# Pairwise field products with the K blocks stationary, and the sum over e on TensorE with a selecting operand

### What does this kernel compute?

```python
e = stack([tbl_f[ids[:, f]] for f in range(32)], axis=1)      # 512 x 32 x 64
# every pair i < j of the 32 fields: 496 pairs, each with a 64x64 block of its own
z = einsum('bpe,fpe,bpf->bp', e[:, i], kernel, e[:, j])       # 512 x 496
h = concatenate([z, dense_ctx], axis=1)                       # 512 x 512
h = maximum(h @ W_top1 + b_top1, 0)                           # 512 x 512
h = maximum(h @ W_top2 + b_top2, 0)                           # 512 x 256
y = h @ W_top3                                                # 512 x 1
```

### What does the change do?

The products come out transposed. The K block is now stationary and 64 columns of `x_turned` (the samples) move, so `prod` has e on the partitions and samples on the free axis, and the multiply takes `x_turned` in place of `x_nat`. The sum over e is then over partitions: TensorE multiplies `prod` by `select_sb`, a matrix of zeros with one column of ones for each half of the partitions. A window of 32 columns of it sets which two rows of a 32-row part of `z` the sum is added to; three slots at a time for the first 186 slots (192 columns), one at a time for the last 62. `z` comes out already turned, so its tiles need no turning. The sums of ScalarE, GpSimd and VectorE go; all turns share one PSUM bank; the bias and the dense features of layer 1 are one matmul; w1 is loaded in two parts.

```diff
-OWN_EARLY, OWN_AFTER, LAST_CUT = 2, 4, 3
+OWN = [(8, 0, 4), (15, 4, 4)]
+SUM_LAG = 2
+Z_TILES = 4
+FIRST_TILES = Z_TILES - 1
+FIRST_SLOTS = FIRST_TILES * P // 2
+Q = 32
...
+def z_place(slot):
+
+    if slot < FIRST_SLOTS:
+        group, tile = divmod(slot, FIRST_TILES)
+    else:
+        group, tile = slot - FIRST_SLOTS, FIRST_TILES
+    return tile, Q * (group % 4), 2 * (group // 4)
+
+
+def unit_sums(u):
+
+    sums, start, end = [], FIRST_SLOT[u], FIRST_SLOT[u + 1]
+    for first in range(0, FIRST_SLOTS, FIRST_TILES):
+        if start < first + FIRST_TILES <= end:
+            sums.append((first, FIRST_TILES))
+    return sums + [(slot, 1) for slot in range(max(start, FIRST_SLOTS), end)]
...
+    steps, turned = [("turn", 0)], 1
     for u, (k, g, n) in enumerate(UNITS):
...
+        while turned <= (2 * (g + n) - 1 if k is None else k):
+            steps.append(("turn", turned))
             turned += 1
...
+        if u > SUM_LAG:
+            steps.append(("sum", u - SUM_LAG - 1))
+        steps += [("products", u), ("multiply", u)]
+    return steps + [("sum", NU - 3), ("sum", NU - 2), ("layer1", 0), ("sum", NU - 1), ("bias", 2), ("first tiles",), ("layer1", 1)]
...
         def _(pool):
...
-            for u in FOLDED:
...
         def _(act):
...
-                if step[0] == "sum" and ACT_SLOTS[step[1]]:
...
+            act.wait_ge(z_first_done, 4)
+            nc.scalar.activation(z_t[:, 0:FIRST_TILES, :], z_first_ps.rearrange("p (t b) -> p t b", b=B),
+                                 ACT.Copy).then_inc(z_first_out, 1)
...
         def _(dve):
...
-                            x_nat[:, g:g + n, :].unsqueeze(1).to_broadcast([P, 2, n, E]),
+                            x_turned[:, g:g + n, :].unsqueeze(1).to_broadcast([P, 2, n, E]),
                             ALU.mult).then_inc(prod_done, 1)
-                if step[0] == "sum" and step in DVE_SUMS:
...
-                if step[0] == "folded":
...
         def _(pe):
             def turn(step):
...
+                k = step[1]
+                if k:
+                    pe.wait_ge(turned_out, k)
+                pe.wait_ge(gathered[k], 16)
...
                     pe.wait_ge(turned_out, turns_out(("turn", k)))
-                    for c in range(2):
-                        cols = slice((FIRST_SLOT[u] + c * n) * E, (FIRST_SLOT[u] + (c + 1) * n) * E)
-                        for r in range(2):
-                            last = tile(r, c, at, 0, n * E, k, cols)
+                    for m in range(n):
+                        for r, c in ((0, 0), (1, 1), (0, 1), (1, 0)):
+                            at_k = (FIRST_SLOT[u] + c * n + m) * E
+                            last = tile(r, c, at, m * B, (m + 1) * B, k, slice(at_k, at_k + E))
...
-                return nc.tensor.matmul(ring[out, at + r, start:stop], x_turned[rows, k, :], k_sb[rows, cols],
+                return nc.tensor.matmul(ring[out, at + r, start:stop], k_sb[rows, cols], x_turned[rows, k, :],
                                         start=True, stop=True)
...
+            def sums(u):
+
+                if u == 0:
+                    pe.wait_ge(select_in, 16)
+                if FIRST_SLOT[u + 1] > FIRST_SLOTS:
+                    pe.wait_ge(turned_out, STAGES)
+                pe.wait_ge(prod_done, mults(u))
+                for slot, n in unit_sums(u):
+                    tile, part, row = z_place(slot)
+                    out = z_last_ps if tile == FIRST_TILES else z_first_ps
...
+                    last = nc.tensor.matmul(out[part:part + Q, :], select_sb[:, Q - 2 - row:2 * Q - 2 - row],
+                                            prod[:, slot:slot + n, :].rearrange("p s b -> p (s b)"),
+                                            start=row == 0, stop=done)
...
+            def layer1_first():
+
+                pe.wait_ge(w1_in, 16 * W1_DMAS)
+                pe.wait_ge(z_first_out, 1)
                 for half in range(2):
+                    cols = slice(half * HALF1, (half + 1) * HALF1)
+                    nc.tensor.matmul(h1_first_ps[half * B:(half + 1) * B, :], dense_sb[:, :], w1_dense_sb[:, cols],
+                                     start=True, stop=False)
+                for t in range(FIRST_TILES):
...
```

More of the change, by code:

```diff
@@ L68, in make_units @@
         units += [(k, g, min(PER_BANK, k - g)) for g in range(0, k, PER_BANK)]
[L69 to L72, removed]
+        units += [(None, m, n) for after, m, n in OWN if after == k]
+    (k, g, n), own = units[-2:]
+    return units[:-2] + [own, (k, g, n // 2 + 1), (k, g + n // 2 + 1, n // 2)]
 def unit_slots(unit):
@@ L92 @@
 assert CHUNK_AT[-1] == SLOTS * E
-FOLDED = [u for u in range(NU) if POOL_SLOTS[u]]
+def z_place(slot):
[10 more added lines that the diff above has]
+    return sums + [(slot, 1) for slot in range(max(start, FIRST_SLOTS), end)]
@@ L97, in make_steps @@
 def make_steps():
-    steps = [("turn", 0), ("turn", 1)]
-    turned = 2
+    steps, turned = [("turn", 0)], 1
     for u, (k, g, n) in enumerate(UNITS):
[L104 to L107, removed]
+        while turned <= (2 * (g + n) - 1 if k is None else k):
+            steps.append(("turn", turned))
             turned += 1
[L109 to L117, removed]
@@ L118, in make_steps @@
-    steps += [("folded", u) for u in FOLDED if ("folded", u) not in steps]
-    return steps + [("sum", NU - 1), ("bias", 2), ("tile", Z_TILES - 1), ("first tiles",), ("layer1", Z_TILES - 1)]
+        if u > SUM_LAG:
+            steps.append(("sum", u - SUM_LAG - 1))
+        steps += [("products", u), ("multiply", u)]
+    return steps + [("sum", NU - 3), ("sum", NU - 2), ("layer1", 0), ("sum", NU - 1), ("bias", 2), ("first tiles",), ("layer1", 1)]
 STEPS = make_steps()
-TURNS = [s for s in STEPS if s[0] in ("turn", "tile")]
@@ L124, with build @@
-DVE_SUMS = [s for s in STEPS if s[0] == "folded" or (s[0] == "sum" and (
-    ACT_SLOTS[s[1]] + POOL_SLOTS[s[1]] < len(unit_slots(UNITS[s[1]]))))]
-def build(nc, ids, table, kblocks, dense, w1, b1, w2, b2, w3, ident, halves_of, fold, y):
+TURNS = [s for s in STEPS if s[0] == "turn"]
+FIRST_UNIT = min(u for u in range(NU) if FIRST_SLOT[u + 1] >= FIRST_SLOTS)
+def build(nc, ids, table, kblocks, dense, select, w1, w1_dense, w2, b2, w3, ident, halves_of, fold, y):
     with ExitStack() as ctx:
@@ L145, in build @@
         prod = sb("prod", [P, SLOTS, E])
-        z = sb("z", [P, Z_TILES * TILE])
+        select_sb = sb("select_sb", [P, 2 * Q - 2])
         z_t = sb("z_t", [P, Z_TILES, B])
@@ L150, in build @@
         w3_sb = sb("w3_sb", [P, P])
-        b1_sb = sb("b1_sb", [2, HALF1])
+        dense_sb = sb("dense_sb", [DENSE + 1, B])
+        w1_dense_sb = sb("w1_dense_sb", [DENSE + 1, D1])
         b2_sb = sb("b2_sb", [N2, P])
@@ L162, in build @@
         turn_ps = ps("turn_ps", [P, BANK])
-        h1_ps = ps("h1_ps", [P, BANK])
-        h1_first_ps = h1_ps[:, 0:HALF1]
+        z_ps = ps("z_ps", [P, BANK])
+        z_first_ps = z_ps[:, 0:FIRST_TILES * B]
+        z_last_ps = turn_ps[:, 0:B]
+        h1_first_ps = z_ps[:, 0:HALF1]
         free, freed_next = 2 * (NU % RING), 2 * ((NU + 1) % RING)
@@ L176, in build @@
         k_in = [sem(f"k_in{n}") for n in range(len(CHUNKS))]
-        bias1_in = sem("bias1_in")
+        select_in = sem("select_in")
+        w1_in = sem("w1_in")
         tower_in = sem("tower_in")
@@ L182, in build @@
         prod_done = sem("prod_done")
[L183 to L186, removed]
+        z_first_done = sem("z_first_done")
+        z_first_out = sem("z_first_out")
+        z_last_done = sem("z_last_done")
+        z_last_out = sem("z_last_out")
         h1_first_done = sem("h1_first_done")
@@ L197, in build @@
         block = ctx.enter_context(nc.Block())
-        TOWER_DMAS = 7
+        W1_DMAS, TOWER_DMAS = 3, 5 + N2
         def turns_out(step):
             return TURNS.index(step) + 1
-        def turn_buf(step):
-            return (h1_ps if step[0] == "turn" and step[1] % 2 else turn_ps)[:, 0:B]
         def mults(u):
             return u + 1 + sum(k is None for k, _, _ in UNITS[:u + 1])
[L213 to L218, removed]
         @block.sync
@@ L229, in _ @@
                 load_k(n)
-            sp.dma_start(b1_sb[:, :], b1).then_inc(bias1_in, 16)
-            sp.dma_start(halves_sb[:, :], halves_of).then_inc(bias1_in, 16)
+            sp.dma_start(select_sb[:, :], select).then_inc(select_in, 16)
             for n in range(3, len(CHUNKS)):
                 load_k(n)
-            sp.dma_start(w1_sb[:, :, :], w1).then_inc(tower_in, 16)
-            sp.dma_start(z[:, SLOTS:], dense).then_inc(tower_in, 16)
+            sp.dma_start(dense_sb[:, :], dense).then_inc(w1_in, 16)
+            sp.dma_start(w1_dense_sb[:, :], w1_dense).then_inc(w1_in, 16)
+            sp.dma_start(w1_sb[:, 0:FIRST_TILES, :], w1[:, 0:FIRST_TILES, :]).then_inc(w1_in, 16)
+            sp.dma_start(w1_sb[:, FIRST_TILES, :], w1[:, FIRST_TILES, :]).then_inc(tower_in, 16)
```

(95 more changed lines are left out.)

### Where does the old version spend its time?

The page is one execution under the profiler, slowest core; times in us unless marked ns, Lnnn a source line. Parts: engine busy times, 40 slices in busy tenths (PEclk is TensorE's granted clock), DMA queues, the critical chain, the costliest instruction groups (busy, mean ns, idle before and its releaser), DMA issues.

```text
span 62.3 us, 1086 instructions; the slowest of 8 cores (56.7 to 62.3 us)
## 1 busy us (share of the span) xinstructions
PE 39.0 (63%) x342; PEld 18.5 (30%) x342; DVE 30.6 (49%) x66; ACT 22.9 (37%) x161; POOL 33.4 (54%) x64
## 2 busy tenths in 40 slices
PE   0000003067991599999457596896809799999950
PEld 0000002044741134213233032211207255489910
DVE  0000000002389526567295999999999993011130
ACT  5300001011510113196239498255997964200000
POOL 1288882753577572667999334897268960000000
PEclk9999999999999955558999999999999755555555
DMA  0579999999999999999999950000000000000000
GB/s 0 54 146 272 252 245 332 284 278 350 324 358 324 343 307 316 332 322 326 336 317 307 353 209 26 0 0 5 0 0 11 0 0 0 0 0 11 0 0 0
DMA packets 4004, 10.49 MB, mean 168 GB/s; under 512 B 1048, under 2 KB 1310, under 8 KB 3870
## 3 DMA queue, kind: packets, MB, share of 16 engines
q1 hardware_dynamic: 3486, 9.89, 50.7%
q0 software_dynamic: 512, 0.53, 3.8%
HBM read 10.41 MB, written 0.00 MB: 167 GB/s over the span
## 4 chain that ended last, share of the span: by engine, by line
DMA 25%; DVE 22%; PE 18%; POOL 12%; SPq 11%; issue 6%; ACT 2%; POOLq 0%
DMA k_sb<-kblocks 25%; DVE prod L310 14%; SPq L224 8%; POOL prod L270 6%; POOL x_nat L261 5%; PE h_ps L401 4%; DVE z L319 4%; PE ring L451 3%; PE ring L426 3%; DVE z L324 2%; ACT prod L284 2%; PE ring L413 2%; PE h_ps L393 2%; PE ring L388 2%; PE turn_ps L352 1%
## 5 line engine op out<-in xcount | busy, mean ns | idle before, releaser
L310 DVE TENSOR_TENSOR prod<-ring,x_nat 128x1024 f32<-128x1024 f32 (+7 forms) x23 | 19.4, 846 | 20.5 <-PE ring L388 20.4
L388 PE MATMUL ring<-k_sb,x_turned 64*64 64x512 f32 (+7 forms) x216 | 22.9, 509 | 2.7 <-DVE prod L310 2.0
L261 POOL DMA_INDIRECT x_nat<-table,row_sb x16 | 15.4, 965 | 8.8 <-DMA k_sb<-kblocks 6.0
L284 ACT ACTIVATE prod<-prod 128x64 f32<-128x64 f32 x70 | 16.9, 243 | 4.2 <-DVE prod L310 4.1
L270 POOL TENSOR_TENSOR prod<-prod 128x64 f32<-128x64 f32 (+13 forms) x28 | 14.7, 536 | 5.9 <-DVE prod L310 4.8
L284 ACT ACTIVATION_READ_ACCUMULATOR prod<-prod 128x1 f32 x70 | 13.1, 187 | 0.0
L352 PE MATMUL turn_ps<-ident_sb,x_nat 128*64 128x64 f32 x32 | 3.4, 298 | 12.4 <-DMA x_nat<-table,row_sb 12.3
L388 PEld LDWEIGHTS ring<-k_sb,x_turned 64*64 64x64 f32 x216 | 6.8, 151 | 9.1 <-DVE prod L310 6.4
L319 DVE TENSOR_REDUCE z<-prod 128x2 f32<-128x128 f32 (+7 forms) x19 | 8.1, 426 | 0.0
L279 ACT ACTIVATE x_turned<-turn_ps 128x64 f32<-128x64 f32 x8 | 1.8, 222 | 15.0 <-PE turn_ps L352 15.0
L352 PEld LDWEIGHTS turn_ps<-ident_sb,x_nat 128*64 128x64 f32 x32 | 2.2, 178 | 16.0 <-issue 15.9
(11 more groups left out here) (23 smaller groups left out, 14.2 us busy)
## 6 DMA issues: line engine op xcount, KB each, us to landing
k_sb<-kblocks SPq DMA_DIRECT2D x14, 512.0 KB, 13.9
w_sb<-w SPq DMA_DIRECT2D x1, 1024.0 KB
k_sb<-kblocks SPq DMA_DIRECT2D x3, 256.0 KB, 5.0
w_sb<-w SPq DMA_DIRECT2D x1, 512.0 KB
x_nat<-table,row_sb POOLq DMA_INDIRECT x16, 6.8
ident_sb<-ident SPq DMA_DIRECT2D x1, 64.0 KB, 2.9
w_sb<-w SPq DMA_DIRECT2D x2, 32.0 KB
fold_sb<-fold SPq DMA_DIRECT2D x1, 32.0 KB
```

Source lines behind the costliest of these rows:

```text
L261: pool.indirect_dma_start(x_nat[:, k, :], None, table, bass.IndirectOffsetOnAxis(ap=row_sb[:, k:k + 1], axis=0)).then_inc(gathered[k], 16)
L284: nc.scalar.activation(prod[:, s, :], prod[:, s, :], ACT.Copy, accum_out=z[:, s:s + 1]).then_inc(act_sums, 1)
L310: nc.vector.tensor_tensor(prod[:, s:s + 2 * n, :].rearrange("p (j g) e -> p j g e", j=2), ring[:, at:at + 2, 0:n * E].rearrange("p j (g e) ...
L388: return nc.tensor.matmul(ring[out, at + r, start:stop], x_turned[rows, k, :], k_sb[rows, cols], start=True, stop=True)
```

### How fast was the old version?

| | |
|---|---|
| time, median of 3 runs | 64.05 us (63.9 to 64.58) |
| profiled execution | 64.07 us; span of its slowest core 62.3 us, of the eight 56.7 to 62.3 us |
| mean granted TensorE clock | 0.839 on the slowest core (7), 0.970 on core 4, whose span was 57.2 us |
| busy in the span of core 7 | PE 39.0 us, VectorE 30.6, ScalarE 22.9, GpSimd 33.4 |
| turning the 16 gathers (L352) | 64 instructions, 3.4 + 3.4 us busy, 298 and 303 ns each |
| finishing the folds (L324 DVE) | 3.6 us, 14 instructions |

### Did it help?

Change in run time: +19.1%.

The change makes the kernel slower: 78.22 us (76.17 to 80.01, 4 runs) against 64.31 us, a ratio of 1.191 with a 95% interval of 1.146 to 1.236. The profiled execution took 76.17 us, and its cores' spans are 70.9 to 74.0 us. The ratios here leave out executions in which one die was disturbed, so they can differ from the quotient of two medians.

What follows compares the result with a forecast made beforehand. Multiplies and sums, then the tower, were taken to bound the old kernel. With the change, TensorE ending at 46 us, 7 us of tower (span given as 53 us) and 1.8 us around it gave 54.5 us, range 49.5 to 60.5.

Steps and rivals of the forecast that it cites:

- VectorE bounds the kernel before from 36 us on, and loses its sums: After the transfers, multiplies and sums bound the kernel; VectorE loses 8.1 and 3.6 us of sums, keeps 19.4 us of multiplies.
- 14 to 20 ns for a product instruction over four tiles, read from a burst of eight: TensorE's products: each 64-column instruction over all four 64x64 tiles costs 14 to 20 ns.
- the term of the products: TensorE's products: 992 instructions of 64 columns take 14 to 20 us.
- 8 to 14 us for the sums: TensorE's sums: 124 instructions of 192 columns, at 47 to 94 ns, and 124 of 64 take 8 to 14 us.
- 28 to 40 us of TensorE work without a gap, so an end at 41 to 53 us: TensorE before the tower: products, sums and 6 us of turns, from 12.6 us on; end taken as 46 us.
- The rival, weight loads and sums that don't overlap, 90 us: TensorE: 33 ns a product, 180 ns a 192-column sum, 69 us needed, kernel about 90 us; slower had chance 0.07.
- A dense TensorE keeps the full clock, tower 7 us: Tower: TensorE dense before it should keep full clock, so 7 us instead of 10 us at half clock.

### Why was the prediction wrong?

**The main cause.** Each K block now needs a weight load and a matmul of its own, twice for each float32 product: 992 pairs of instructions where there were 216, with the same columns streamed. While the kernel runs, TensorE's program arrives in 10 transfers of 16 KB, where there were 3. TensorE runs out of instructions at the borders between them, and the rate at which they arrive limits its pace. With the old operand order put back in the products alone, and everything else of the change kept (the results are then other numbers), the kernel took 64.91 us (64.13 to 65.56), beside 64.21 us of the kernel before and 78.22 us of the change. With narrow products alone put into the kernel before, it became 6.1% slower (4.9 to 7.4%).

**How it costs, in two parts.** While K fills the transfer engines (up to 36 us), one transfer of instructions comes late enough to stop TensorE for 1.4 to 4.4 us inside a unit that has no wait, on all eight cores; three cores of die 0 had another stop of 1.1 to 2.3 us before it. When only 5 of the 17 K transfers were made, the spans on die 0 fell from between 70.9 and 73.0 us to between 63.9 and 65.6 us. On core 0 some 2.5 us of these 7 are the clock and not the stop: the 126 matmuls behind the stop took 6.7 us, at a granted clock of 0.56, and 4.2 us at 1.00 with few K transfers. That the stop is one for instructions was shown by putting 16 pairs ahead of the stream: it moved by exactly 16 pairs, from 60 and 4 to 44 and 20.

After 36 us, 126 pairs take 2.1 us when their instructions are there, but 3.49 us from one border to the next: 27 ns a pair, not 16. In the changed kernel a stretch of 126 took 3.4 to 4.8 us, most of it filled with TensorE's own work, with stops of 0.2 to 0.7 us. With 208 of the sum instructions left out the stretches still took 3.4 us or more, all but one (2.99 us). The rate is thus a floor on the average and not on each stretch: with the sums in batches one stretch took 2.71 us on all eight cores, and the next one 3.9 to 4.5 us. The work on either side of a border doesn't hide it: 1.41 us stood open at one border behind the K traffic (narrow products in the kernel before, core 1), and 3.84 us at one within it (the changed kernel, core 0).

Point by point:

- *VectorE bounds the kernel before from 36 us on, and loses its sums*: right as a reading. VectorE has 22.5 us of work left in a span of 74.0 and waits 41.5 us for products. But freeing it gains nothing even with the products put back (64.91 us): TensorE is then busy without a gap from 36 to 54 us, at a clock of 1.00.
- *14 to 20 ns for a product instruction over four tiles, read from a burst of eight*: right as a pace (64 in 1.0 us), and wrong as the price of 992. A burst of eight lies between two borders; a stream of 992 crosses one about every 126 pairs. This is the step that failed: the term of the products was worked out from the burst, and waits for instructions, of which there was no term at all, came on top. The products are busy 25.9 us, not 14 to 20, and TensorE idles 10.4 us more ahead of them, 5.6 of these put down to "issue".
- *8 to 14 us for the sums*: 16.0 us busy (12.8 + 3.2). By the prediction's own prices the upper end is nearer 16. The three-slot sums cover 192 slots and not 186, so there are 128 instructions of 192 columns and 112 of 64, not 124 and 124; that changes little. With all but 32 of these 240 left out the kernel still took 73.74 us: the products alone run into the supply of instructions.
- *28 to 40 us of TensorE work without a gap, so an end at 41 to 53 us*: on the slowest core the last sum ahead of the tower ended at 66 us, some 56 us after the first turn. (The end at 46 us, 7 us of tower and 1.8 us around the span add up to 54.8 us, not 54.5.)
- *The rival, weight loads and sums that don't overlap, 90 us*: not what happened. 64 products start within 1.0 us, though the load of each lasts 129 to 135 ns (core 6, 41.5 to 42.5 us), so the loads overlap; 24 sums of 64 columns start 14 ns apart (core 6, from 65.7 us). The price was looked for in the array, and it was in the supply of instructions.
- *A dense TensorE keeps the full clock, tower 7 us*: the tower part is right, with 7.8 us from its first matmul to the end on core 6, at a clock of 1.00 from 68 to 73 us. That the density keeps the clock up was the author's assumption, and no run varies it alone. The clock was 1.00 with the products put back, where TensorE has no gap from 36 to 54 us (core 0). But in the changed kernel the clock fell in the middle: behind its 3.84 us stop core 0 took 1.99 us for 64 products, at a granted clock of 0.50, and core 4 took 1.16 us for the same 64 at 1.00, behind a stop of 2.92 us.

**What the runs refuted on the way.** Turning from products to sums and back shows gaps of 148 and 256 ns between starts (core 6 of the changed kernel). With 17 of these places removed, by summing in five batches, the kernel took 78.29 us: the gaps went, and the stops at the borders from matmul 718 on grew from between 0.2 and 0.7 us to between 0.3 and 1.4 us. A saving in TensorE's own work was worth nothing here, while its instructions set the pace.

**What stays open.** How the loss divides between the two parts isn't measured for all cores. On die 1, VectorE and ScalarE waited 2.6 to 4.4 us for some of TensorE's signals (up to 10.9 us with few K transfers, which kept that run at 77.74 us in spite of die 0's gain). Two cores had such a wait of 4.2 us with the products put back, and the kernel before has none; no run explains it. The narrow products alone cost the kernel before 4 to 6 us, and the change costs 14: that the 240 instructions of the sums add the rest through the same supply is likely, but was not shown. With most of the sums left out the kernel was still 1.7 us above the 72 us that the supply was expected to allow (0.5 us in its two fastest runs). TensorE there also waited 0.41 us at several units for ScalarE or VectorE; what that adds was not measured.

### What carries over to other kernels?

Count the instructions of the busiest engine, not only its columns: with the narrower operand moving, the same stream took 4.6 times as many product instructions (992 against 216), and TensorE got them at 27 ns a pair although it could run them at 16. Before moving work to an engine, ask also whether that engine becomes the next limit: here TensorE did, even with wide products. Choose as stationary the operand that serves the widest stream (here x_turned, up to 512 columns of K for each load: 64.91 us against 78.22 us). In a profile, an idle stretch inside a group without waits, released by "issue", at the same instruction on every core, may be a wait for the program itself; adding a few dead instructions ahead of it tests this at once, as the stop then moves by as many.

### What did the runs show of the hardware that was not expected?

- The stop at a border was longer under the kernel's own data traffic: behind matmul 340 it was 3.84 us on core 0 while K was loading (1.4 to 4.4 us on the eight cores), and 0.55 us when most of K was left out (0.55 to 1.03 us).
- The granted-clock row isn't the whole story early on: on core 6 of the changed kernel a turn took 0.48 us up to 24 us and 0.34 us at 26 and 29 us, with the row at 1.00 for both. The cause isn't shown.
- Between a product (tile 64x64) and a sum (128x32) starts lie further apart: from 40 us on, on core 6 of the changed kernel, 148 or 149 ns from product to sum and 149 to 299 ns back, most often 256, with 16 ns between products.
